# Low parts of the first layer's hidden activations: made by VectorE in place of GpSimd

**Trace summary.** How to read it: one execution, slowest core, us unless ns; L and a number is a source line. 1 busy time by engine, 2 the same in 40 slices (tenths; PEclk the granted TensorE clock), 3 DMA queues, 4 the chain that set the end, 5 groups by cost and what they waited for, 6 DMA issues and landing times. The chain is left out here.

```text
span 1336.0 us, 22415 instructions
## 1 busy us (share of the span) xinstructions
PE 1239.1 (93%) x7620; PEld 501.6 (38%) x7676; DVE 852.5 (64%) x1643; ACT 806.5 (60%) x1491; POOL 610.2 (46%) x741
## 2 busy tenths in 40 slices
PE   4799999999999999999999999989999998999998
PEld 1222324333343333433334333332232332467665
DVE  3898876576565655656656565678787788344343
ACT  1277675555555556555555655667677678865664
POOL 7335863644536455354443543336452210554450
PEclk9799999999999999999999999999999999999999
DMA  6543444332323314233141332424344351110000
GB/s 172 142 111 102 118 131 123 87 82 70 100 48 84 85 59 102 61 84 81 60 104 39 84 77 61 116 66 116 90 122 113 90 116 57 42 33 33 17 33 32
DMA packets 103284, 111.63 MB, mean 84 GB/s; under 512 B 19456, under 2 KB 81664, under 8 KB 103168
## 3 DMA queue, kind: packets, MB, share of 16 engines
q1 hardware_dynamic: 90272, 92.32, 27.3%
q10 hardware_dynamic: 12896, 17.84, 4.1%
HBM read 63.21 MB, written 46.66 MB: 82 GB/s over the span
## 5 line engine op out<-in xcount | busy, mean ns | idle before, releaser
L926 DVE TENSOR_REDUCE nmax<-ps 128x1 bf16<-128x512 f32 x1024 | 652.7, 686 | 348.1 <-PE ps L562 346.1
L790 ACT ACTIVATE probs<-ps 128x512 f32<-128x512 f32 x1024 | 551.5, 596 | 407.2 <-PE ps L577 406.6
L591 PE MATMUL ps_o<-probs,v_sb 128*32 128x512 f32 x2048 | 273.3, 604 | 9.8 <-ACT oraw L822 6.0
L562 PE MATMUL ps<-stack 48*128 48x512 f16 x1024 | 217.2, 384 | 13.9 <-DMA stack<-img 8.4
L695 PE MATMUL ps<-w,hT 128*128 128x256 f16 x1536 | 209.1, 274 | 8.2 <-DVE x_sb L979 4.8
L577 PE MATMUL ps<-stack 49*128 49x512 f16 x1024 | 203.7, 386 | 13.4 <-ACT probs L790 4.4
L677 PE MATMUL ps<-xnTf,w 128*128 128x512 f16 x768 | 187.1, 380 | 4.4 <-ACT probs L790 3.4
L577 PEld LDWEIGHTS ps<-stack 49*128 49x128 f16 x1024 | 49.8, 93 | 328.4 <-issue 154.8
L695 PEld LDWEIGHTS ps<-w,hT 128*128 128x128 f16 x1536 | 136.2, 98 | 94.3 <-issue 58.4
L1236 POOL CAST hT<-h 128x512 f16<-128x512 f32 x64 | 39.0, 610 | 181.4 <-ACT h L845 181.4
L971 DVE SCALAR_TENSOR_TENSOR hT<-h,up,hT 128x512 f16<-128x512 f32 x64 | 53.7, 839 | 105.6 <-ACT hT L853 105.5
(11 more groups left out here) (107 smaller groups left out, 1131.9 us busy)
## 6 DMA issues: line engine op xcount, KB each, us to landing
img<-qhl SPq DMA_DIRECT2D x192, 128.0 KB
stack<-img SPq DMA_DIRECT2D x62, 384.0 KB, 5.9
oscr<-oraw ACTq DMA_DIRECT2D x64, 256.0 KB, 4.0
rbc<-rscr SPq DMA_DIRECT2D x32, 256.0 KB
num<-oscr SPq DMA_DIRECT2D x32, 256.0 KB
cT<-in_ctx SPq DMA_DIRECT2D x15, 512.0 KB, 3.7
x_sb<-in_x SPq DMA_DIRECT2D x8, 512.0 KB, 4.7
out<-x_sb SPq DMA_DIRECT2D x8, 512.0 KB, 2.9
```

The costliest lines, as they stand in the source:

```text
L562: last = pe.matmul(out_ap, stack[rows, q, qt * P:(qt + 1) * P], stack[rows, k, :], start=True, stop=not masked)
L591: last = pe.matmul(ps_o[32 * j:32 * (j + 1), :], v_sb[:, r % 2, kt * H + (g % TB) * G + j, :], probs[:, n % 3, j, :], start=(kt == 0), sto ...
L790: act.activation(probs[:, e % 3, j, :], ps[:, BANK["e", g, kt, j], :], ACT.Exp, scale=1.0 / DH**0.5).then_inc(kdrained, 1)
L926: dve.tensor_reduce(nmax[:, g % 2, c:c + 1], ps[:, BANK["s", g, qt, pair, a], :], AX_X, ALU.max).then_inc(qdrained, 1)
```

**Timings so far.**

| | before |
|---|---|
| time, median of 3 runs | 1337.32 us (1337.2 to 1337.42) |
| profiled execution: its own time | 1337.85 us |
| profiled execution: its span | 1336.0 us |
| PE busy | 1239.1 us (93%) |
| DVE busy | 852.5 us (64%) |
| ACT busy | 806.5 us (60%) |
| POOL busy | 610.2 us (46%) |

**Task.**

```python
x = x + L0_xattn(layernorm(x), ctx, ctx, mask)
x = x + L0_ffn(layernorm(x))        # the change is in here
x = x + L1_xattn(layernorm(x), ctx, ctx)
x = x + L1_ffn(layernorm(x))

def L0_ffn(x):                       # 16 blocks of 64 hidden features, the best 4 of each token kept
    prob = softmax(x @ router_w.T + router_b)
    mask = top4(prob)
    h = relu(where(mask, x @ w1.T + b1, 0))
    return h @ w2.T + b2
```

**Modification.** The subtraction that makes the low part for r < B moves from POOL's function to DVE's `hidden_low`, behind DVE's maxima of the slot in which ACT applies the relu; the high part stays on POOL.

```diff
             def hidden_low(r, c):
                 n = NC * r + c
                 dve.wait_ge(hhi, n + 1)
+                if r < B:
+                    dve.tensor_tensor(hT[:, n % 3, 1, :], h32[:, n % 2, :], hT[:, n % 3, 0, :], ALU.subtract).then_inc(hlo, 1)
+                    return
                 dve.scalar_tensor_tensor(hT[:, n % 3, 1, :], h32[:, n % 2, :], up[:, 1, 3:4], hT[:, n % 3, 0, :],
                                          ALU.mult, ALU.subtract).then_inc(hlo, 1)
...
-                    if 8 * t + s - 1 in F_AT and F_AT[8 * t + s - 1][0] >= B:
+                    if 8 * t + s - 1 in F_AT:
                         hidden_low(*F_AT[8 * t + s - 1])
...
-            def hidden_halves(r, c):
+            def hidden_high(r, c):
                 n = NC * r + c
                 pool.wait_ge(kdrained, KD["h", r, c] + 1)
                 need(pool, yp, n - 2, n - 2)
                 pool.tensor_copy(hT[:, n % 3, 0, :], h32[:, n % 2, :]).then_inc(hhi, 1)
-                pool.wait_ge(hhi, n + 1)
-                pool.tensor_tensor(hT[:, n % 3, 1, :], h32[:, n % 2, :], hT[:, n % 3, 0, :],
-                                   ALU.subtract).then_inc(hlo, 1)
...
                     if 8 * t + s - 1 in F_AT and F_AT[8 * t + s - 1][0] < B:
-                        hidden_halves(*F_AT[8 * t + s - 1])
+                        hidden_high(*F_AT[8 * t + s - 1])
```

**Outcome.** Slower: a run takes 3.6% more time than it did.

The kernel became slower: 1387.18 us median (1383.41 to 1390.02) against 1337.85 us in the same comparison, a ratio of 1.0361 with a 95% interval of 1.0342 to 1.038. The forecast was 1348 us with a range up to 1362 us: the right way, and far too little. The span of the profiled execution went from 1336.0 to 1386.1 us.

What follows compares the result with a forecast made beforehand. The prediction took TensorE, 93% busy, to bound the kernel. It summed 1337 + 3 (ordinary chunks) + 10 (late chunks) = 1350 us, and took 1348 us since a stall lets the others catch up; range 1337 to 1362 us.

Steps and rivals of the forecast that it cites:

- VectorE's 64 subtractions take 0.65 to 0.84 us each: Low parts moved to VectorE: 64 subtractions of about 0.65 to 0.84 us replace GpSimd's 64 of 1.16 us, off the path.
- An ordinary chunk delays the maxima by 0.7 us, which costs 0.05 us: VectorE's maxima behind the subtraction end about 0.7 us later, just fitting; 0.05 us on each of 56 chunks, 3 us.
- One chunk in each run finds GpSimd late, and VectorE sits that out; net 1.3 us, 10 us in all: GpSimd's late cast delays VectorE's maxima some 2.2 us; TensorE stalls 1.7 us, saves a 0.4 us wait; net 1.3, eight times.
- TensorE's own waits for the low part, 3.4 us, go: TensorE waited 8 times for the low part, 3.4 us in all; the 0.4 us wait at each late chunk goes.
- A stall lets the others catch up: Reason given for taking 1348 us where the sum came to 1350 us.
- The way to the other side, that spare banks cover every delay: Spare score banks hide every delay, TensorE's 3.4 us of waits go, 1334 us; faster by over 0.2% had chance 0.15.
- two terms: The sum's additions to 1337 us: 3 us for 56 ordinary chunks and 10 us for eight late chunks.

**Why the prediction had the direction and missed the size.**

The main cause of the 49 us is that VectorE's subtraction, which reads two SBUF tensors, stands still while GpSimd runs an instruction of its own, and that the row maxima queued behind it, which free the PSUM banks that TensorE waits for, then come late: TensorE's waits for the maxima grew from 4.2 to 34.7 us. With a one-input instruction of the same length in its place (it leaves the subtraction out) the kernel took 1359.3 us, against 1387.2 us with the subtraction and 1338.7 us for the kernel before: 28 of 49 us. Some 3 of these 28 are an estimate of the clock's part: the trace with the subtraction has six drops of TensorE's clock (9.7 us by the lengths of the slots), that with the one-input instruction four (6.2 us).

Point by point:

- *VectorE's 64 subtractions take 0.65 to 0.84 us each.* This step failed, and most of the loss lies in it: the forecast took this length for every one of them, whatever GpSimd runs beside it. They took 1.25 us in the mean, 0.69 us at the shortest and 2.84 us at the longest. The figure of 0.84 was the mean of VectorE's two-input instruction in the second layer, and that mean already hid the answer, as the view of that line in the trace of the kernel before shows (shortest, median and longest in ns):

```profile
L971 DVE SCALAR_TENSOR_TENSOR hT<-h,up,hT x64: 750/752/2507, 1155.8 to 1328.0; 128x512 f16<-128x512 f32 x64
```

  A mean of 839 over a median of 752 and a longest of 2507 ns says that a few of them were held up: nine took over 0.9 us, each beside an instruction of GpSimd, and none of the 41 without one beside it took over 0.76 us. In the first layer the change itself placed the collision: GpSimd's next instruction used to stand behind its own subtraction; with that gone it started 0.07 us ahead of VectorE's. So in every run chunk 2 met an addition of 2.35 us and chunk 7 a product of 1.27 us, in seven of the eight runs chunk 3 met such a product too, and each of these 23 subtractions ended some 0.55 us after GpSimd's instruction. TensorE's slots grew by 3.39 us in a run for it, an estimate of 27 us in eight. With these three chunks put back on GpSimd the kernel took 1357.5 us. The Trainium skill ("SBUF — State Buffer", section "SBUF: two separate sides") says that VectorE's instructions with two SBUF inputs and GpSimd's that read SBUF share one pair of ports, that whichever starts first has it for its whole instruction and that the other is blocked; the trace agrees, with 2.83 us beside an addition of 2.35 us and 0.69 us alone. For an fp32 addition of two tensors the Trainium skill ("VectorE: DVE Perf Modes", section "The TRN2 errata") has (N + 151) / 0.96 ns, 691 ns for 512 elements; the shortest subtraction here took 691 ns.

- *An ordinary chunk delays the maxima by 0.7 us, which costs 0.05 us.* The delay fits ahead of TensorE's next use of the bank: with chunks 1, 2, 3 and 7 back on GpSimd and the other 32 on VectorE the slots of the middle of the kernel kept their lengths to 0.01 us. The time was 1340.6 us against 1338.7, in keeping with 0.05 us for each of the 32 (1.6 us; measured 1.9, interval 0.5 to 3.1). The mistake was to count 56 chunks as ordinary where 23 of them were held up by over 1 us each.

- *One chunk in each run finds GpSimd late, and VectorE sits that out; net 1.3 us, 10 us in all.* The mechanism was right: it is the chunk behind the normalisation, VectorE waited 3.43 us for the cast, TensorE 1.50 and 0.21 us for banks, and the slot grew by 1.68 us net, an estimate of 13.4 us in eight runs. With this chunk alone put back on GpSimd the kernel took 1368.5 us, 19 us less; the 5 us over 13.4 fall together with fewer drops of the clock (one in the profiled execution between 100 and 1330 us, against six).

- *TensorE's own waits for the low part, 3.4 us, go.* They did, and it is lost in the rest.

- *A stall lets the others catch up.* It did not: the slots after a stall keep their old length, so each stall adds whole to the time. And beside the stalls stood a second price that was not in the sum. In six of the lengthened slots the granted clock fell to 0.50 (1.2 GHz) for about 3 us (588 to 591 us is one), where the kernel before had 1.00 from 100 to 1330 us. Some 9 of the 49 us stand beside such drops: the whole loss less 40.5 us of steady slot lengths. This share comes from the traces alone; no experiment took the clock's part away by itself, and what brings a drop on stays open. With chunks 2, 3 and 7 put back on GpSimd, and with the one-input instruction, the clock fell also at 189 us, ahead of the first low part, where the kernel before has the same waits and kept 1.00.

The way to the other side, that spare banks cover every delay, holds for the 32 chunks other than 1, 2, 3 and 7, and was not borne out by the rest. The sum had 13 us for two terms that measured about 2 and 13.4; it lacked the 27 us of the held-up subtractions and the 9 us of the clock.

**What to carry to other kernels.**

Before moving a two-input elementwise instruction from GpSimd to VectorE, look up what GpSimd will run at that moment once the instruction is gone, and count that instruction's whole length on VectorE; read the shortest, median and longest time of a similar instruction, since a mean above the median can be the sign of such meetings. If VectorE's queue holds work that TensorE waits for, the length of one held-up instruction and the lateness of the engine that feeds it matter, not the sum of busy time. Where two programs have the same order on the bounding engine, laying the starts of its slots side by side gives the loss by place, and a few chunks moved back confirm it.

**What the runs showed of the hardware that was not expected.**

- VectorE's two-input f32 subtraction of 128x512 took 0.69 us alone, 1.74 us beside a GpSimd product of 1.28 us and 2.83 us beside an addition of 2.35 us. A cast on GpSimd, with one input, holds it up as well: 1.07 us beside one of 0.62 us, and then the next GpSimd instruction, a subtraction, took 1.47 us, where its median is 1.158; with the one-input instruction on VectorE it took 1.17 us at most.
- The other way round VectorE was first: in the second layer of the kernel before its two-input instruction began at 1178.61 us and GpSimd's addition 0.16 us later. VectorE's kept its 0.75 us, and GpSimd's took 2.82 us in place of 2.35. Starts close together do not tell by themselves who waits: in the same trace a scaling that GpSimd began at 1155.73 us, 0.08 us ahead of such an instruction, took 1.10 us where its median is 0.55, and VectorE's kept its 0.75 us.
- A reduction with one SBUF input at the same places took 685 to 687 ns, all 64 of them.
- The additions with one operand in PSUM and one in SBUF (128x512, f32) kept their 0.68 us in the kernel after (0.69 at most), also inside a GpSimd addition of 2.36 us.
